# Channel attention: the bound chosen in the layout of the scans, then laid out by queries

**Trace summary.** How to read it: one execution, slowest core, us unless ns; L and a number is a source line. 1 busy time by engine, 2 the same in 40 slices (tenths; PEclk the granted TensorE clock), 3 DMA queues, 4 the chain that set the end, 5 groups by cost and what they waited for, 6 DMA issues and landing times. The chain is left out here.

```text
span 10641.3 us, 230549 instructions
## 1 busy us (share of the span) xinstructions
PE 9061.7 (85%) x100183; PEld 6522.0 (61%) x100183; DVE 8466.9 (80%) x11259; ACT 4765.9 (45%) x9155; POOL 3871.1 (36%) x1555
## 2 busy tenths in 40 slices
PE   7975788799999999999999488888888888779977
PEld 5642222466666666666666377777777777746525
DVE  6677787788887877887888599999999999877532
ACT  5631332355555555555555244444444444312232
POOL 0000000222222322222223288888888888600000
PEclk9975787899999999999999699999999999889978
DMA  0000000111111111111111000000000000144300
GB/s 10 1 3 4 0 0 0 41 26 25 40 26 38 29 36 27 26 38 28 26 26 29 10 1 1 1 1 1 1 1 1 1 1 1 25 85 95 80 4 10
DMA packets 160386, 213.17 MB, mean 20 GB/s; under 512 B 52283, under 2 KB 76745, under 8 KB 158540
## 3 DMA queue, kind: packets, MB, share of 16 engines
q1 hardware_dynamic: 159372, 198.42, 8.1%
HBM read 100.77 MB, written 3.15 MB: 10 GB/s over the span
## 5 line engine op out<-in xcount | busy, mean ns | idle before, releaser
L1657 POOL TENSOR_TENSOR E<-K,X 128x2048 f32<-128x2048 f32 (+9 forms) x768 | 2722.9, 3577 | 671.0 <-DVE EV L1690 345.9
L1346 POOL TENSOR_TENSOR B<-raw,rot 128x512 f32<-128x512 f32 x768 | 1144.0, 1512 | 2788.8 <-DVE raw L1384 2788.8
L1641 ACT ACTIVATE E<-E 128x512 f32<-128x512 f32 (+63 forms) x4096 | 1355.0, 407 | 1683.9 <-DVE E L1681 1683.9
L1580 PE MATMUL ps<-ident,E 128*128 128x128 f32 (+15 forms) x10240 | 1377.5, 290 | 448.8 <-ACT E L1641 447.4
L1580 PEld LDWEIGHTS ps<-ident,E 128*128 128x128 f32 (+15 forms) x10240 | 1183.3, 138 | 551.1 <-ACT E L1641 508.7
L1681 DVE TENSOR_TENSOR E<-E,ps 128x2048 f32<-128x2048 f32 (+9 forms) x768 | 1317.5, 1715 | 6.5 <-POOL E L1657 6.5
L1690 DVE TENSOR_TENSOR EV<-E,ps 128x2048 f32<-128x2048 f32 (+9 forms) x768 | 1307.8, 1703 | 0.1
L1580 PE MATMUL ps<-ident,EV 128*128 128x128 f32 (+15 forms) x10240 | 1295.3, 280 | 0.0
L1580 PEld LDWEIGHTS ps<-ident,EV 128*128 128x128 f32 (+15 forms) x10240 | 1151.4, 134 | 31.9
L108 PE MATMUL ps<-qkv,xsT 128*128 128x512 f32 (+1 forms) x3072 | 1109.8, 604 | 57.4 <-ACT kT L1310 42.0
L1184 PE MATMUL ps<-ident,A 128*128 128x128 f32 x3072 | 712.7, 278 | 19.6 <-issue 9.8
(11 more groups left out here) (389 smaller groups left out, 15060.7 us busy)
## 6 DMA issues: line engine op xcount, KB each, us to landing
V<-V SPq DMA_DIRECT2D x1440, 64.0 KB, 2.3
spread<-l2f_rows SPq DMA_DIRECT2D x128, 512.0 KB, 8.7
qkv<-in_L_ffn_Wqkv SPq DMA_DIRECT2D x6, 1536.0 KB
wo<-in_L_ffn_Wo SPq DMA_DIRECT2D x6, 512.0 KB
rot<-in_rotary SPq DMA_DIRECT2D x24, 128.0 KB
wo<-in_L_attn_Wo SPq DMA_DIRECT2D x128, 4.0 KB
wd<-in_L_ffn_w_down SPq DMA_DIRECT2D x2, 1024.0 KB, 15.9
out<-x SPq DMA_DIRECT2D x1, 2048.0 KB
```

The source lines that it names most:

```text
L1346: i_ = e.tensor_tensor(sl["B"][:, j, :, o:o + 32], sl["raw"][:, j, :, i:i + 32], w["rot"][:, 2 + j, t, o:o + 32].unsqueeze(1).to_broadcast ...
L1580: i = c.pe.matmul(c.ps[0:r, sl["bank"] + bank, q:q + P], by_key(buf, nk, n)[:, k, q:q + r], c.ident[:, :], start=k0 + k == 0 and q == 0, s ...
L1641: i = e.activation(E[:, k, 0:seen(k0 + k)], E[:, k, 0:seen(k0 + k)], ACT.Exp)
L1657: e.tensor_tensor(E, keys.unsqueeze(2).to_broadcast(shape), bound.unsqueeze(1).to_broadcast(shape), ALU.subtract).then_inc(differences)
```

**Old kernel.**

- time before, median of 3 (us): 10652.31 (10651.83 to 10658.29)
- the profiled execution's own time (us): 10642.5
- its span (us): 10641.3
- mean granted TensorE clock: 0.916
- channel attention in the span: first bound work to last (us): 6035 to 9201
- passes in it: 64

**Task.**

```python
def _L2_attn_ref(x, Wq, bq, Wk, bk, Wv, bv, Wo, bo):
    B, S, D = (4, 256, 128)
    H, C = (16, 64)
    HID = H * C
    b, s, _ = x.shape
    inv_sqrt_c = jnp.asarray(1.0 / C ** 0.5, dtype=x.dtype)
    Q = (x @ Wq + bq).reshape(b, s, H, C) * inv_sqrt_c
    K = (x @ Wk + bk).reshape(b, s, H, C)
    V = (x @ Wv + bv).reshape(b, s, H, C)
    scores = jnp.einsum('bshq,bshk->bshqk', Q, K)
    mask = jnp.triu(jnp.ones((C, C), dtype=bool), 1)
    scores = jnp.where(mask, jnp.asarray(-jnp.inf, scores.dtype), scores)
    w = jax.nn.softmax(scores, axis=-1)
    attn = jnp.einsum('bshqk,bshk->bshq', w, V)
    attn = attn.reshape(b, s, HID)
    return attn @ Wo + bo
```

**Modification.** The two scans stay. VectorE then overwrites `least`, contiguous and in the layout of the scans, with `most` where `R` (the positive part of the query) isn't zero. ScalarE lays the result out by queries into `X`, and GpSimd's first difference of a pass waits for that. Before, ScalarE laid `least` out into `X` while VectorE made `most`, and VectorE then wrote the chosen elements of `most` into `X`, in steps of 8 elements and in falling order. Choice and layout change places in the list: the choice now follows `most` directly, in step 7, and the layout stands in step 8.

```diff
-        prologue = lambda g: [[("k_mm", g), ("q_mm", g), ("v_mm", g)], [("copies", g), ("least", g)], [("most", g), ("spread", g)], [("bound", g)]]
+        prologue = lambda g: [[("k_mm", g), ("q_mm", g), ("v_mm", g)], [("copies", g), ("least", g)], [("most", g), ("bound", g)], [("spread", g)]]
...
                 elif name == "copies":
                     sl = slots[it % 2]
                     if it >= 2:
                         e.wait_ge(differences, nth["difference", last(it - 2)])
-                        e.wait_ge(bounds, nth["bound", it - 2])
...
                 elif name == "spread":
                     sl = slots[it % 2]
-                    e.wait_ge(least, nth["least", it])
+                    e.wait_ge(bounds, nth["bound", it])
                     e.activation(falling(sl["X"][:, :]), by_head(sl["least"][:, :]), ACT.Copy).then_inc(laid)
...
                     if it % U == 0:
-                        e.wait_ge(bounds, nth["bound", it // U])
+                        e.wait_ge(laid, nth["spread", it // U])
...
-                    i = e.tensor_tensor_scan(sl[name][:, :], start[:, :], sl["keys"][:, :], 0.0, ALU.add, op)
-                    i.then_inc(least if name == "least" else own.up())
+                    e.tensor_tensor_scan(sl[name][:, :], start[:, :], sl["keys"][:, :], 0.0, ALU.add, op).then_inc(own.up())
                 elif name == "bound":
 
                     sl = slots[it % 2]
                     e.wait_ge(own.sem, own.n)
-                    e.wait_ge(laid, nth["spread", it])
-                    e.copy_predicated(falling(sl["X"][:, :]), by_head(sl["R"][:, :].bitcast(I32)), by_head(sl["most"][:, :])).then_inc(bounds)
+                    e.copy_predicated(sl["least"][:, :], sl["R"][:, :].bitcast(I32), sl["most"][:, :]).then_inc(bounds)
```

More of the change, by code:

```diff
@@ L1545, in l2_attention @@
         nth = ordinals(order)
-        (k_mm, q_mm, v_mm, copied, least, laid, bounds, differences, scaled, exped, den_mm, ev, num_mm, quotients, out_mm, added) = (
-            c.sem("l2a_" + n) for n in ("k_mm", "q_mm", "v_mm", "copied", "least", "laid", "bounds", "differences", "scaled", "exped", "den_mm", "ev",
+        (k_mm, q_mm, v_mm, copied, laid, bounds, differences, scaled, exped, den_mm, ev, num_mm, quotients, out_mm, added) = (
+            c.sem("l2a_" + n) for n in ("k_mm", "q_mm", "v_mm", "copied", "laid", "bounds", "differences", "scaled", "exped", "den_mm", "ev",
                                        "num_mm", "quotients", "out_mm", "added"))
```

**Forecast.** The prediction took VectorE, busy 484.6 of 500 us, to bound the kernel. Its terms, 1.0 + 0.3 - 0.1 = 1.2 us a pass, gave 77 us over 64 passes: 10575 us, range 10500 to 10620.

**After the run.** New time over old: 1.0056, so slower.

| | before | after |
|---|---|---|
| time, median (us) | 10652.07 (10648.04 to 10658.29, 4 runs) | 10712.72 (10698.31 to 10734.65, 4 runs) |
| profiled execution: time / span (us) | 10642.5 / 10641.3 | 10710.7 / 10709.5 |

The ratio is 1.0056, with a 95% interval of 1.0043 to 1.0069: the kernel became slower by 60.65 us, 0.95 us for each of the 64 passes.

A forecast was written before the change was run, and what follows sets the result against it.

The forecast's parts named there:

- VectorE sets the pace: In the changed stage VectorE is busy 484.6 of 500 us, so its gain in one pass counts 64 times.
- the wait before the first scan: VectorE's only idle time, 15.4 us of 500, waiting for ScalarE's copies; the change was said to leave it alone.
- The price of the contiguous form: VectorE's predicated copy: contiguous likeliest costs half of 2.09 us, gaining 1.0 us a pass, perhaps 1.5 us.
- the 1.2 us forecast as the sum of all terms: Gain a pass on VectorE: 1.0 + 0.3 - 0.1 us, or 77 us over 64 passes.
- The long scan of `most`: VectorE's 2315 ns scan, possibly disturbed by ScalarE's layout: up to 1.1 us a pass free, counted as 0.3 us net.
- The third term: On VectorE the choice directly follows its scan and must wait for it to finish: a loss of 0.1 us a pass.
- The layout would perhaps lengthen a multiply: ScalarE's layout now runs beside a VectorE multiply and may lengthen it, by 1.1 us in the slower case.
- ScalarE has room for it: ScalarE, busy 237.6 of 500 us, has room for the layout in step 8; no new wait should matter.
- GpSimd's first difference has no new wait: GpSimd's first difference of the next pass comes several microseconds after the layout, so no new wait should matter.
- The strongest way to the slower side: Copy equally costly in any layout, `most` still slow, a multiply 1.1 us longer: 10729 us; slower at all had 0.04.

**Why the prediction was wrong.**

The main cause: the change moved the choice directly behind the scan of `most`, and there it meets a GpSimd instruction (the difference of unit 10, the next to last of a pass) that the scan has just held up. VectorE's copy, which reads more than one operand from SBUF, has to wait for that instruction's end. Its own work is 0.73 us, and it took 2.71 us. With the contiguous choice back in step 8, one step later, it took 0.74 us and the kernel 10534.84 us, against 10647.57 us before the change on the same chip (ratio 0.9893). With the order alone changed and the old strided copy kept, the copy grew from 2.50 to 4.44 us and the kernel took 10825.74 us (ratio 1.0171). Form gains and place loses; together they made 10712.72 from 10652.07 us.

- VectorE sets the pace, and what it gains or loses in a pass counts 64 times: right. The loss of 0.93 us a pass is found on VectorE alone. Averaged over 61 passes and taken from start to next start, `most` grew from 2.27 to 2.78 us and the copy from 2.10 to 2.62 us, the multiply behind the choice's old place shrank from 2.44 to 2.20 us, and the wait before the first scan, which the prediction had left as it was, grew by 0.16 us: 0.51 + 0.51 - 0.24 + 0.16 = 0.94 us.
- The price of the contiguous form, put at half of 2.09 us: too cautious. Undisturbed it takes 728 ns against 2504 ns, and it holds the next instruction back by 0.64 us instead of 2.09 us: 1.45 us less, near the 1.5 us that the prediction gave as the most. The half came from two ScalarE instructions that differ in more than the form of the output, for one reads SBUF and the other PSUM. With the contiguous choice in its old step the kernel gained 1.76 us a pass, more than the 1.2 us forecast as the sum of all terms. What was missing is the condition "undisturbed".
- The long scan of `most`, 2315 ns against its twin's 1225 ns, was tentatively put down to ScalarE's layout in the same step, and 0.3 us of it was counted as gain: this step failed. After the change no layout runs beside the scan, and it took 2743 ns. Cutting GpSimd's instructions of that moment into pieces of one key, and nothing else, brought it to 1536 ns. The cause was GpSimd, and the clue stood in the trace of before: the twin ran without the delay, while GpSimd was idle. Read rightly, it would have said that a second instruction of this kind, put behind the first, would queue as well. `most` grew by the change because it now came 1.80 us after the start of the GpSimd instruction that it waits for in every pass, where before it came 1.80, 2.36 or 2.72 us after it; why that shifted stays open.
- The third term, 0.1 us for a choice that follows its scan directly: the bubble itself is there and small (0.03 us a pass of idle time in the trace), but the price of the new place was the wait for GpSimd, about 2.0 us (2715 - 728 ns). This is the term that turned the sign: without it the contiguous form's gain of 1.45 us, and 0.24 us on the multiply, would have outweighed what `most` and the first wait lost (0.51 and 0.16 us).
- The layout would perhaps lengthen a multiply: it doesn't. Beside it the 2048-element multiply took 2.27 us, as others of its size do elsewhere in the pass; before, directly behind the strided copy, it took 2.53 us. That ScalarE has room for it, and that GpSimd's first difference has no new wait, was right too: GpSimd waits for the layout once, at the start of the stage, and that wait was 185.3 us where it had been 186.1 us on the copy.
- The strongest way to the slower side that was named rested on a copy that costs the same in any layout and on a slower multiply. Neither happened; the sign came from a third thing that was not on the list. That its 10729 us lies near the measured 10712.72 us is chance.

The Trainium skill has this rule, in "SBUF — State Buffer", section "SBUF: two separate sides": VectorE and GpSimd share a port pair as an exclusive lock, held for the whole instruction, and a VectorE instruction with two SBUF inputs needs it against a GpSimd instruction that reads SBUF. By that rule scan and copy wait and the multiplies with one PSUM operand do not, and the traces agree: 2.74 and 2.71 us against 1.22 and 0.73 us for the first two, while the 1408-element multiply issued at 7518.22 us, 0.27 us after a GpSimd instruction of 3.47 us had begun, ended 1.61 us later, well before that instruction's end. With GpSimd in pieces the waits shrank to 0.31 and 0.24 us, as a wait for the end of one instruction does. How much longer the wait can get when GpSimd's instructions follow each other without a gap is told under what the runs showed.

**What to carry to other kernels.**

When two instructions of one kind and size differ in time (here 1225 and 2315 ns), find out which engine's activity differs beside them before giving the difference to a neighbour; such a number is a wait that hides in a busy time, and no view of idle time shows it. On VectorE, an instruction that reads two or more operands from SBUF should stand where GpSimd is between instructions, not behind another of its kind: here the first one holds GpSimd's next instruction back, and the second then pays for it in full. Where it can't be moved, cutting GpSimd's instructions at that moment can shrink the wait to one short piece: here it did for scan and copy in all passes from the third on, and that alone was worth 1.5% (from 1.0056 to 0.9902 of the time before). It isn't free, for eight pieces took 4.40 us where one instruction took 3.45 us, and it gives no bound: in the second pass a scan waited for a long instruction and eight pieces behind it.

**What the runs showed of the hardware.**

- A predicated copy of 128x512 took 0.73 us contiguous and 2.50 us with its output in steps of 8 elements (32 bytes) and falling order, with no GpSimd instruction under way when it was issued: a factor of 3.4. On ScalarE a copy of that size with that output pattern took 1192 ns, where one from PSUM with contiguous output took 594 ns.
- A VectorE instruction that reads two or more operands from SBUF waited for the GpSimd instruction under way (which reads SBUF too), and the wait shows as busy time. In the kernel before, a scan of 1.22 us took 2.75, 2.20 or 1.85 us by its place and ended 1.08 us after GpSimd's instruction in all 62 passes. A multiply of 128x1024 with both operands in SBUF ended 1.08 us after GpSimd's too (2.30 us), where one with an operand in PSUM took 1.23 us; a reduction of that size with one operand, in SBUF, took at most 1.22 us.
- Where a scan and a copy stood back to back, the two engines took turns: a GpSimd difference of 1536 elements, scan, a difference of 1024 elements, copy, with the second difference stretched from about 2.37 us (an estimate from its neighbours in size) to 3.29 us by the scan. But once in every trace a scan was passed over: it waited 7.1 us for two GpSimd instructions in a row (8.30 us in all), and with GpSimd in pieces for nine of them (9.32 us). What decides who goes next is not shown.
- The disturbance settles into a fixed pattern. In the changed kernel the copy had a median and a maximum of 2715 ns both, so that a wait looks like a constant cost of the instruction; only the least of 64, 728 ns, gave it away.
